# Rounding order, ScalarE copies and row sums around four attentions, 256 tokens, fp32, one core

**Profile.** How to read it: one execution, slowest core, us unless ns; L and a number is a source line. 1 busy time by engine, 2 the same in 40 slices (tenths; PEclk the granted TensorE clock), 3 DMA queues, 4 the chain that set the end, 5 groups by cost and what they waited for, 6 DMA issues and landing times. The chain is left out here.

```text
span 332.9 us, 6455 instructions
## 1 busy us (share of the span) xinstructions
PE 318.9 (96%) x2219; PEld 273.1 (82%) x2219; DVE 226.5 (68%) x426; ACT 196.2 (59%) x467; POOL 192.1 (58%) x169
## 2 busy tenths in 40 slices
PE   7999999999999999999979899999999998999996
PEld 7788786789776899977979678878899767999884
DVE  4999988759686603586597685075438888999700
ACT  3898979146993524344369992565827782675200
POOL 4878715136990673600256996474767891689900
PEclk9999999999999999999999999999999999999999
DMA  7970460039993161000049998054343652100000
GB/s 231 374 289 0 154 237 0 2 113 324 349 388 125 43 191 30 24 2 0 0 141 306 368 389 289 2 158 128 95 128 127 186 169 59 32 2 0 3 32 32
DMA packets 25842, 45.93 MB, mean 138 GB/s; under 512 B 3794, under 2 KB 3794, under 8 KB 25810
## 3 DMA queue, kind: packets, MB, share of 16 engines
q1 hardware_dynamic: 25522, 45.47, 41.0%
q10 hardware_dynamic: 288, 0.05, 0.1%
HBM read 44.99 MB, written 0.52 MB: 137 GB/s over the span
## 5 line engine op out<-in xcount | busy, mean ns | idle before, releaser
L2111 POOL TENSOR_TENSOR wl<-wraw,wh 128x512 fp32r<-128x512 f32 x120 | 162.0, 1350 | 58.6 <-ACT wh L1810 49.3
L1810 ACT ACTIVATE wh<-wraw 128x512 fp32r<-128x512 f32 (+1 forms) x136 | 78.3, 629 | 17.9 <-PE bank L570 6.9
L579 PE MATMUL bank<-XT,wh 128*128 128x256 f32 x208 | 51.4, 285 | 0.0
L579 PE MATMUL bank<-XT,wl 128*128 128x256 f32 x208 | 50.8, 283 | 0.0
L579 PEld LDWEIGHTS bank<-XT,wh 128*128 128x128 f32 x208 | 39.8, 191 | 1.1 <-issue 0.9
L579 PEld LDWEIGHTS bank<-XT,wl 128*128 128x128 f32 x208 | 39.8, 191 | 0.0
L2101 POOL TENSOR_TENSOR rstd<-ve,half 128x1 f32<-128x1 f32 x14 | 8.3, 596 | 45.4 <-DVE ve L1206 42.0
L1869 ACT ACTIVATE PR<-bank,nmax 128x256 f32<-128x256 f32 (+1 forms) x64 | 28.8, 464 | 5.9 <-DVE nmax L1384 3.0
L586 PE MATMUL bank<-XT,wh 128*128 128x256 f32 x208 | 28.7, 283 | 0.0
L586 PEld LDWEIGHTS bank<-XT,wh 128*128 128x128 f32 x208 | 26.6, 192 | 0.0
L566 PE MATMUL bank<-wh,XT 128*128 128x512 f32 x56 | 22.7, 406 | 0.7 <-POOL wl L2111 0.7
(11 more groups left out here) (322 smaller groups left out, 716.4 us busy)
## 6 DMA issues: line engine op xcount, KB each, us to landing
wraw<-in_weights SPq DMA_DIRECT2D x88, 256.0 KB, 5.1
wraw<-in_sp_w SPq DMA_DIRECT2D x28, 256.0 KB, 3.7
wraw<-in_ffn_w SPq DMA_DIRECT2D x24, 256.0 KB, 5.0
wraw<-in_tm_w SPq DMA_DIRECT2D x16, 256.0 KB, 5.6
rslot<-in_rows SPq DMA_DIRECT2D x9, 256.0 KB, 6.6
X<-in_x SPq DMA_DIRECT2D x2, 256.0 KB, 3.2
router_w<-in_routers SPq DMA_DIRECT2D x1, 512.0 KB
out<-ZN SPq DMA_DIRECT2D x2, 256.0 KB, 2.0
```

What stands on the lines that cost most here:

```text
L579: mm(ps[:, f * N:(f + 1) * N], part[:, token(2 * (j % 2) + f)], src[0][:, c, :], start=begin, stop=False, skip_group_check=True)
L1810: s.activation(parts(k)[0], raw(k, choice), ACT.Copy, scale=scale).then_inc(high_done, 1)
L2111: g.tensor_tensor(lo, raw(k, choice), hi.bitcast(F32), ALU.subtract).then_inc(low_done[0], 1)
```

**Starting point.**

- median of three runs: 335.53 us (334.78 to 337.05)
- the profiled execution, its own time: 334.69 us
- its span: 332.9 us
- TensorE matmuls busy: 318.9 us (96%)
- TensorE weight loads busy: 273.1 us (82%)
- VectorE busy: 226.5 us (68%)
- ScalarE busy: 196.2 us (59%)
- GpSimd busy: 192.1 us (58%)
- granted TensorE clock: 1.00

**Task.**

```python
# layer 0: the graph convolution; adjacency without weights, normalized by its row sums
adj = zeros((n, n)); adj[src, dst] = 1; adj[dst, src] = 1
adj = adj + eye(n)
deg = sum(adj, axis=1); dinv = 1 / sqrt(deg)
gnn = (adj * dinv[:, None] * dinv[None, :]) @ (xn @ weight) + bias
x = x + gnn + mix(xn)            # mix: linear attention, ends with "@ Wp + bp"
# four softmax attentions with 8 heads of 64: ffn (layer 0), spatial, temporal (causal), cross (layer 1)
att = softmax(q @ k.T * 64 ** -0.5, axis=-1)
o = (att @ v) @ Wo + bo
# the end
x = x + gelu(h2 @ mlp_w1.T + b1) @ mlp_w2.T + b2
```

**Patch.** Six parts. (1) In all attentions the four quarters that stood behind heads 3 to 6 and the last three are laid out anew: one behind each of heads 1 to 4, four behind head 7. (2) Behind head 7 ScalarE copies `r0` and then the last turned tile (`t7`), which VectorE copied before; then come the four quarters, then `r1`. (3) For the spatial attention `tm_q` and `tm_k` are no longer rounded ahead of the keys and ahead of the attention, but behind its heads; each half of the keys' low parts follows the queries' half, and the fourth quarter of `sp_v` gets its low part from VectorE, not GpSimd. (4) The row sums are taken before the identity is added, plus 1. (5) The two bias rows are added to each other, then their sum to X. (6) The last 128 tokens are added and stored in two halves of columns.

```diff
--- before.py
+++ after.py
@@ -139,7 +139,8 @@
 
 TURN = turns()
 ATTENTIONS = ["ffn", "sp", "tm", "cr"]
-QUARTERS_BEHIND = [[], [0], [], [1], [2], [3], [4], [5, 6, 7]]
+QUARTERS_BEHIND = [[], [0], [1], [2], [3], [], [], [4, 5, 6, 7]]
+SPATIAL_QUARTERS = [[0], [1, 2], [3], [4, 5], [6], [7], [], range(8, 16)]
 LOWS_BY_VECTOR, LOWS_BY_POOL = ["ffn", "cr"], ["sp", "tm"]
 SPLIT_SCORES = ["ffn", "sp", "cr"]
 
@@ -189,7 +190,7 @@
 
 LOW_ON_VECTOR = [4 * WEIGHTS.index(w) + c for w, cs in (("mix_v", (1, 3)), ("mix_k", (2, 3)), ("mix_q", (1, 3)), ("ffn_q", (3,)), ("ffn_k", range(DC)),
                                                         ("sp_q", (3,)),
-                                                        ("sp_k", range(DC))) for c in cs]
+                                                        ("sp_k", range(DC)), ("sp_v", (3,))) for c in cs]
 LOW_ON_POOL = [k for k in range(4 * len(WEIGHTS)) if k not in LOW_ON_VECTOR]
 
 HIGH = both("xT0", "mix.oT", "xT1", "xT2", "g.msg", "per.oT")
@@ -526,10 +527,12 @@
                         for b in range(2):
                             sp.dma_start(omega[64 * b:64 * b + 64, i, 64 * b:64 * b + 64], omegas[i, :, :])\
                               .then_inc(params_loaded, 16)
-            for t in range(NT):
-                sp.wait_ge(out_ready, t + 1)
-                sp.dma_start(out[t * P:(t + 1) * P, :], ZN[:, t, :]).then_inc(out_stored, 16)
-            sp.wait_ge(out_stored, 16 * NT)
+            sp.wait_ge(out_ready, 1)
+            sp.dma_start(out[0:P, :], ZN[:, 0, :]).then_inc(out_stored, 16)
+            for i in range(2):
+                sp.wait_ge(out_ready, 2 + i)
+                sp.dma_start(out[P:2 * P, i * N:(i + 1) * N], ZN[:, 1, i * N:(i + 1) * N]).then_inc(out_stored, 16)
+            sp.wait_ge(out_stored, 16 * 3)
 
 
         @block.tensor
@@ -1393,11 +1396,12 @@
                     if p == HP:
                         ahead_of_last()
                     for h in pair_of(p - 1):
+                        if h == H - 1:
+                            invert_sums(1)
+                            continue
                         w = 3 * P if causal else 4 * P
                         filled(dve, f"{name}.t{h}")
                         v.tensor_copy(PT[:, h % 4, 0:w], bank(f"{name}.t{h}")[:, 0:w]).then_inc(read_of(f"{name}.t{h}"), 1)
-                        if h == H - 2:
-                            invert_sums(1)
                 behind_probs()
                 for j in range(2):
                     dve.wait_ge(acc_full, 2 * a + j + 1)
@@ -1533,10 +1537,11 @@
                 last = v.tensor_tensor(adj[:, t, :], bank("cntT")[:, t * N:(t + 1) * N], cnt[:, t, :], ALU.max)
             last.then_inc(read_of("cntT"), 1)
             stored(dve, "cntT")
+            link(v.tensor_reduce(deg[:, :], adj[:, :, :], AX.X, ALU.add))
+            v.tensor_scalar(deg[:, :], deg[:, :], 1.0, None, ALU.add).then_inc(deg_ready, 1)
             for t in range(NT):
                 last = v.tensor_tensor(adj[:, t, token(t)], adj[:, t, token(t)], ident[:, :], ALU.add)
             link(last)
-            v.tensor_reduce(deg[:, :], adj[:, :, :], AX.X, ALU.add).then_inc(deg_ready, 1)
             dve.wait_ge(dinv_ready, 1)
             for t in range(NT):
                 last = v.tensor_scalar(adj[:, t, :], adj[:, t, :], dinv[:, t:t + 1], None, ALU.mult)
@@ -1550,7 +1555,7 @@
                 stored(dve, job)
 
 
-            dve.wait_ge(biases_added, 2 * NT)
+            dve.wait_ge(biases_added, 1 + NT)
             for t in range(NT):
                 add_to_x(f"mix_p.{t}")
             for t in range(NT):
@@ -1720,6 +1725,7 @@
             dve.wait_ge(scol_loaded, 16)
             v.tensor_scalar(scol[:, DC:2 * DC], scol[:, DC:2 * DC], SCALE, None, ALU.mult).then_inc(key_bias, 1)
             dve.wait_ge(key_bias, 1)
+            weight_low("sp_v")
             for j in range(2):
                 job = f"sp_q.{j}"
                 dve.wait_ge(q_high, 2 * SPLIT_SCORES.index("sp") + j + 1)
@@ -1728,7 +1734,6 @@
                     last = v.scalar_tensor_tensor(QR[1][:, c, :], bank(job)[:, f * N:(f + 1) * N], scol[:, c:c + 1],
                                                   QR[0][:, c, :].bitcast(F32), ALU.add, ALU.subtract)
                 last.then_inc(read_of(job), 1)
-            for j in range(2):
                 key_low("sp", j, lambda c: scol[:, DC + c:DC + c + 1])
             value_row(0, "sp_v")
 
@@ -1789,10 +1794,12 @@
                 link(v.tensor_copy(chunks(G[0], j), gf[j % 4]))
                 v.tensor_tensor(chunks(G[1], j), gf[j % 4], chunks(G[0], j).bitcast(F32), ALU.subtract)\
                     .then_inc(split_low, 1)
-            for t in range(NT):
-                job = f"down.{t}"
-                filled(dve, job)
-                v.tensor_tensor(ZN[:, t, :], bank(job)[:, :], X[:, t, :], ALU.add).then_inc(out_ready, 1)
+            filled(dve, "down.0")
+            v.tensor_tensor(ZN[:, 0, :], bank("down.0")[:, :], X[:, 0, :], ALU.add).then_inc(out_ready, 1)
+            filled(dve, "down.1")
+            for i in range(2):
+                cs = slice(i * N, (i + 1) * N)
+                v.tensor_tensor(ZN[:, 1, cs], bank("down.1")[:, cs], X[:, 1, cs], ALU.add).then_inc(out_ready, 1)
 
 
         @block.scalar
@@ -1855,6 +1862,12 @@
                 w = H if u < 2 else NT * N
                 s.activation(PT[:, u, 0:w], PT[:, u, 0:w], ACT.Exp)
                 s.activation(PR[:, u, :], PR[:, u, :], ACT.Exp).then_inc(phi_exp, 1)
+
+            def sums_copied(name, j):
+
+                job = f"{name}.r{j}"
+                filled(act, job)
+                s.copy(O[:, j, :], bank(job)[:, :]).then_inc(read_of(job), 1)
 
             def attention(name, *meanwhile):
 
@@ -1871,14 +1884,16 @@
                     last.then_inc(read_of(f"{name}.s{h}"), 1)
                     if name == "tm" and h == H - 1:
                         spatial_high()
-                    for n in QUARTERS_BEHIND[h]:
+                    if h == H - 1:
+                        if a:
+                            lows_there(act, ATTENTIONS[a - 1], 1)
+                        sums_copied(name, 0)
+                        w = 3 * P if causal else 4 * P
+                        filled(act, f"{name}.t{h}")
+                        s.copy(PT[:, h % 4, 0:w], bank(f"{name}.t{h}")[:, 0:w]).then_inc(read_of(f"{name}.t{h}"), 1)
+                    for n in (SPATIAL_QUARTERS if name == "sp" else QUARTERS_BEHIND)[h]:
                         round_quarter(quarters[n])
-                if a:
-                    lows_there(act, ATTENTIONS[a - 1], 1)
-                for j in range(2):
-                    job = f"{name}.r{j}"
-                    filled(act, job)
-                    s.copy(O[:, j, :], bank(job)[:, :]).then_inc(read_of(job), 1)
+                sums_copied(name, 1)
                 for j in range(2):
                     act.wait_ge(acc_read, 1 + NT * a + j + 1)
                     s.copy(by_pairs(OT[0], j), O[:, j, :]).then_inc(heads_high, 1)
@@ -2036,11 +2051,9 @@
             weight_high("sp_v")
             act.wait_ge(scol_loaded, 16)
             query_high("sp", lambda c: scol[:, c:c + 1])
-            weight_high("tm_q")
             act.wait_ge(key_bias, 1)
             key_high("sp", lambda c: scol[:, DC + c:DC + c + 1])
-            weight_high("tm_k")
-            attention("sp", "tm_v", "sp_o")
+            attention("sp", "tm_q", "tm_k", "tm_v", "sp_o")
             act.wait_ge(tcol_loaded, 16)
             for j in range(2):
                 filled(act, f"tm_k.{j}")
@@ -2156,13 +2169,15 @@
             make(g.memset(omega[:, :, :], 0.0))
             assert made[0] == ALL_CONSTS
             weight_low("mix_p")
-            pool.wait_ge(hots_plain, len(PLAIN_ORDER))
-            for i, name in enumerate(("gnn", "mix_p")):
+            for name in ("gnn", "mix_p"):
                 slot = BIAS_ROWS.index(name)
                 pool.wait_ge(row_loaded[slot % ROWS], 16 * (slot // ROWS + 1))
-                for t in range(NT):
-                    g.tensor_tensor(X[:, t, :], X[:, t, :], row(name), ALU.add).then_inc(biases_added, 1)
-                    pool.wait_ge(biases_added, NT * i + t + 1)
+            g.tensor_tensor(row("mix_p"), row("mix_p"), row("gnn"), ALU.add).then_inc(biases_added, 1)
+            pool.wait_ge(biases_added, 1)
+            pool.wait_ge(hots_plain, len(PLAIN_ORDER))
+            for t in range(NT):
+                g.tensor_tensor(X[:, t, :], X[:, t, :], row("mix_p"), ALU.add).then_inc(biases_added, 1)
+                pool.wait_ge(biases_added, t + 2)
 
             pool.wait_ge(deg_ready, 1)
             g.tensor_tensor(dinv[:, :], deg[:, :], half[:, :], ALU.pow).then_inc(dinv_ready, 1)
```

**Predicted.** TensorE was taken as the bound, busy 318.9 of 332.9 us, so only its waits could be won. Gains of 1.0 + 0.6 + 0.3 + 0.4 = 2.3 us gave 333.2 us, between 330.8 and 335.4.

**After the run.** Slower: a run takes 0.74% more time than it did.

The kernel after takes 338.3 us (median of 7 runs, 336.49 to 338.64) against 335.53 us (7 runs of the kernel before): ratio 1.0074, 95% interval 1.0045 to 1.0102, so it is 0.7% slower, about 2.5 us. Ten more runs gave 338.05 us and a ratio of 1.0060 (1.0035 to 1.0085). The profiled execution of after took 336.49 us; its span is 334.6 us against 332.9 us, that is 1.7 us longer.

What follows compares the result with a forecast made beforehand.

Steps and rivals of the forecast that it cites:

- 0.1 us gained at each of four ends, 0.4 us: Attentions' ends: earlier last turned tile and one quarter fewer ahead of head 7, against four quarters ahead of r1; 0.4 us gained.
- The prediction's own rival: Ffn and cross ends: four quarters, 2.2 us, delay rounded heads about 1.5 us each; 336.6 us, no chance of its own.
- one quarter fewer ahead of head 7: Attentions' ends: one quarter fewer stands ahead of head 7 on ScalarE; part of the 0.1 us gained at each end.
- The spatial keys: TensorE's 1.0 us wait for the keys' low parts: ScalarE no longer rounds four quarters ahead; most of it back, counted 1.0.
- The row sums: Wait for normalized adjacency: the identity's 1.23 us on VectorE moves behind the row sums, partly under GpSimd's power; about 0.6 us.
- The output in halves: Last addition, 0.69 us for the whole tile: in halves the second store waits for a half less, about 0.3 us.

**Why the prediction was wrong.**

The prediction was 333.2 us, 0.7% faster; measured were 338.3 us, 0.7% slower, outside the range of 330.8 to 335.4.

**The main cause: what ScalarE does at the end of an attention.** With the new ends put alone into the kernel before, and nothing else of the change, the kernel took 338.44 us (ratio 1.0090, 1.0059 to 1.0122); with the ends alone taken out of the changed kernel it took 334.22 us (0.9972, 0.9949 to 0.9995). In the traces the ends cost 1.26 us in the ffn attention, 1.02 us in the cross attention and 0.67 us behind it, together 2.95 us. ScalarE there rounds four quarters of weights for later ahead of the last row sums and heads, for which TensorE waits.

**The step that failed: "0.1 us gained at each of four ends, 0.4 us".** It counted the earlier copy of the last turned tile as a gain and left the four quarters behind it as a doubt. Two of the ends lost, and the other two won nothing: the spatial attention took 12.68 us from its first scores to the pass of `tm_q` with the new end and 12.67 us with the old one, and from there to the cross attention's first scores, with the temporal attention, TensorE took 59.97 us and 59.96 before. What cost at the ffn and cross ends:

- *The four quarters, 2.19 us, stand in ScalarE's queue ahead of the second copy of row sums and of the first rounding of heads.* Before, three quarters stood there, and ahead of a point where ScalarE had to wait anyway: 0.36 us for TensorE's turned sums and 0.74 us for VectorE's product in the cross attention. After, the turned tile is ready sooner, but the projection needs the rounded heads, not the tile. TensorE waits 1.10 us for them, 0.27 us before. With the four quarters moved behind the rounding of heads, the projections started 0.77 us (ffn) and 0.72 us (cross) earlier by their attention's start. The prediction's own rival named this queue and priced it at 1.5 us for each end; it was right on the cause and about twice too high on this part, and it did not name the two that follow.
- *The quarters moved one head earlier hold back the exponentials.* The prediction took "one quarter fewer ahead of head 7" for a gain and did not ask which exponentials wait behind the earlier quarters. With three of them put back one head later, the ffn attention was 0.50 us and the cross attention 0.30 us shorter. The quarters' number was the same in that run; only their place was different. This and the 0.77 and 0.72 us add up to 1.27 and 1.02 us, as much as the two attentions lost, though the two were never put right in one run; for the copies that ScalarE took over nothing is left.
- *Quarters rounded later release GpSimd later.* GpSimd formed the low parts of `up_2`, a weight of the mlp, until 278.25 us in the kernel after; before, its run of low parts ended at 274.61 us. It so met VectorE's steps with both inputs in SBUF: the second of the two that form the low parts of the heads took 1.61 us, and the first of the two additions of a bias row to the residual 1.77 us. With these low parts of `up_2` cut to 2 columns each of the four steps took 0.68 or 0.69 us and the mlp began 0.64 us sooner behind the projection. The page GPSIMD Engine Reference of the Trainium skill (Key points) says that GpSimd shares its SBUF interfaces with VectorE and that VectorE instructions with two SBUF inputs contend with it. The trace agrees: a product with one input in PSUM took its usual 0.69 us while GpSimd ran, at 274.11 us. The prediction had no term for this.

**The spatial keys: 1.0 us expected, 0.3 us kept.** The gain ahead of the spatial scores came and was larger, 1.63 us, since the wait of 0.47 us for the low part of `sp_v` (the spatial value weight) went too. But the eight quarters taken out there (those of `tm_q` and `tm_k`, the temporal attention's query and key weights) were put between that attention's exponentials: eight stand behind its first six heads, where five stood among the first seven. TensorE then waits 0.73 and 0.45 us for probabilities, and the stretch from the first spatial scores to `tm_q` takes 12.68 us, not 11.38. It takes 12.67 us too where the attentions' ends are as before, so the new order of quarters does it. Of 1.63 us 1.30 are given back. The prediction counted the place the work left, not the place where it went.

**The row sums: 0.6 us expected, 0.8 measured.** Right in kind and undersized: the whole wait of 0.80 us went, as the row sums were ready 1.1 us earlier. By the first ffn scores TensorE was 0.95 us ahead, of which about 0.1 us came from ahead of the row sums. In the two kernels with the old row sums these scores began at 85.48 and 85.74 us, in the six traces with the new ones at 84.32 to 85.19 us, so single starts differ by several tenths for other reasons. The identity's two additions took 0.49 us and not 1.23; GpSimd, which now adds the two bias rows to each other first and then only their sum to X, had ended 2.52 us before its power. Before, its additions to X ran until 54.22 us, and the identity's first addition, begun inside the last of them, took 1.03 us and ended at 54.38 us; the second took 0.28 us, as each does now. That GpSimd's earlier end made the first one quick was not tried by itself. This gain lasts until the ffn attention loses it.

**The output in halves: 0.3 us expected, 0.06 measured.** From the start of the last matmul to the end of the span there were 3.61 us before and 3.55 us after. Two additions of half the columns took 0.76 us, one of all of them 0.69 us, so the last store was issued 1.27 us behind the start of the last matmul, not 1.15.

By the traces: 0.95 us won up to the ffn scores and 0.33 us net at the spatial attention, 2.95 us lost at the ends, 1.7 us slower. The medians differ by 2.8 us; the 95% intervals of the two sets of runs reach down to 1.2 us. A lower granted clock in some executions widens this, but it does so in the kernel before as well, and the main loss stands in a trace at a clock of 0.999 too. In one trace of the changed kernel the clock fell to 0.50, the 1.2 GHz level, at 166 us, behind the router's small matmuls, just as sixteen small matmuls began that only fill a wait (3.55 us for them, 1.95 us before):

```profile
166.00:168.00 2.00, 2.00 (x12) 2.00 (x11) 1.66 (x7) 1.99 (x6) 0.00 (x0) 0.50 0.00 0
168.00:170.00 2.00, 1.54 (x8) 1.32 (x7) 1.90 (x6) 1.38 (x4) 0.00 (x0) 0.67 0.00 0
```

Columns: window, length, busy us (and count) of PE, PEld, DVE, ACT, POOL, then the granted clock, DMA share, GB/s. That stretch cost next to nothing: the wait behind it was 0.57 us instead of 2.13 us and took it up. In two traces of other variants, the one with the old ends and the one with the quarters behind the rounding of heads, the clock fell while TensorE was still at the turns ahead of that fill, 2.5 to 2.7 us behind the start of the router's last small matmuls on X, and not 3.6 us. There the stretch from those small matmuls to `sp_q` (the spatial query weight) took 8.46 and 8.65 us, against 7.70 to 7.78 us in the six other traces. So the moment of this fall may make 0.7 to 0.9 us between two executions; how much of the medians' difference that is stays open.

**What to carry to other kernels.**

When work is moved within the queue of an engine that seems idle, price it where it lands: list what stands behind it in that queue, and which of these the busiest engine waits for. Here an engine busy for 59% of the span cost TensorE 1.5 us at two ends, as 2.19 us of work that nobody needed yet stood ahead of 1.2 us of work that TensorE needed, and 0.8 us more where quarters had moved one head earlier. Follow also what the moved work releases: a weight rounded later let GpSimd run later, next to VectorE's additions, and TensorE began the mlp 0.64 us later.

**What was not expected of the hardware.**

Two VectorE steps on two SBUF tensors of 128x512 fp32 that began while GpSimd was inside a subtraction of the same size took 1.61 and 1.77 us instead of 0.68, and both ended 0.54 us behind the subtraction. A step that began 0.11 us ahead of a subtraction took its 0.68 us, and the subtraction 1.73 us instead of 1.28. The rows look as if the later one of the two waits for the earlier one's end, not as if both ran slower; this is read from them and was not tried by itself. A VectorE step with a PSUM input took 0.69 us while GpSimd ran. Two VectorE additions from PSUM of 128x256 take 0.76 us together, hardly more than one of 128x512 (0.69 us).
